# No-ops that bring TensorE's program to 768 instructions per chunk, with new orders, lags and PSUM banks, in a small language-model tower

**Trace summary.** The page is one execution under the profiler, slowest core; times in us unless marked ns, Lnnn a source line. Parts: engine busy times, 40 slices in busy tenths (PEclk is TensorE's granted clock), DMA queues, the critical chain, the costliest instruction groups (busy, mean ns, idle before and its releaser), DMA issues.

```text
span 561.7 us, 26421 instructions
## 1 busy us (share of the span) xinstructions
PE 504.3 (90%) x11850; PEld 470.8 (84%) x11850; DVE 420.4 (75%) x889; ACT 331.2 (59%) x650; POOL 335.4 (60%) x488
## 2 busy tenths in 40 slices
PE   2898989999899999999999999999999999978873
PEld 2697888888899988998888988889898888978863
DVE  2887678777877878877677778777787787857784
ACT  3466556675466667764556665566676556655541
POOL 4685666665766666666566567666666655434450
PEclk9999999999899999998899899999999999989998
DMA  6110000011110101111010111101011100000011
GB/s 196 29 46 25 22 13 14 20 40 41 41 40 23 34 30 38 41 40 42 21 35 27 40 42 41 41 21 37 26 41 40 41 23 22 22 21 14 30 40 56
DMA packets 14645, 20.46 MB, mean 36 GB/s; under 512 B 2372, under 2 KB 12486, under 8 KB 14534
## 3 DMA queue, kind: packets, MB, share of 16 engines
q0 software_dynamic: 3072, 8.43, 5.5%
q1 hardware_dynamic: 11462, 10.36, 5.5%
HBM read 10.39 MB, written 8.39 MB: 33 GB/s over the span
## 4 chain that ended last, share of the span: by engine, by line
PE 86%; issue 6%; DVE 3%; POOL 2%; ACT 1%; DMA 1%; DVEq 0%; POOLq 0%
PE ps L903 33%; PE ps L893 26%; PE ps L883 8%; PE ps L994 8%; PE ps L1009 8%; PE ps L985 2%; DMA row<-table,id_sb 1%; PE ps L924 1%; POOL row L304 1%; POOL ctx_lo L349 0%; ACT xn L456 0%; DVE base_lo L668 0%; POOL attention L366 0%; DMA id_sb<-ids 0%; DVE wq_lo L604 0%
## 5 line engine op out<-in xcount | busy, mean ns | idle before, releaser
L349 POOL TENSOR_TENSOR ctx_lo<-ctx_t,ctx_hi 128x512 fp32r<-128x512 f32 x32 | 41.2, 1289 | 112.0 <-ACT ctx_hi L479 112.0
L505 ACT ACTIVATE k_slots<-ps,k_bias,const_sb 128x256 f32<-128x256 f32 x128 | 61.8, 562 | 31.8 <-PE ps L893 31.6
L304 POOL DMA_INDIRECT row<-table,id_sb x64 | 64.8, 1012 | 17.3 <-issue 14.3
L366 POOL TENSOR_TENSOR attention<-probs,prob_inv 128x1024 f32<-128x1024 f32 x32 | 61.3, 1917 | 17.4 <-DVE prob_inv L756 17.2
L497 ACT ACTIVATE gate_exp<-gate_shift 128x16 f32<-128x16 f32 x32 | 6.9, 216 | 108.4 <-DVE gate_shift L779 108.4
L456 ACT ACTIVATE xn<-h,ln_shift,ln_rstd 128x256 f32<-128x256 f32 x128 | 69.5, 594 | 2.0 <-POOL ln_shift L336 1.4
L994 PE MATMUL ps<-k_slots,q_t 32*32 32x64 f32 x4096 | 52.8, 224 | 12.9 <-issue 12.8
L994 PEld LDWEIGHTS ps<-k_slots,q_t 32*32 32x32 f32 x4096 | 44.8, 103 | 17.8 <-issue 15.5
L738 DVE TENSOR_REDUCE score_max<-ps 128x32 f32<-128x1024 f32 x32 | 39.2, 1224 | 23.5 <-PE ps L994 21.8
L1009 PE MATMUL ps<-probs_t,v_sb 32*32 32x64 f32 x4096 | 48.9, 225 | 8.8 <-issue 7.7
L674 DVE TENSOR_TENSOR xn_lo<-ps,xn_hi 128x512 fp32r<-128x512 f32 x32 | 22.1, 690 | 46.0 <-ACT xn_hi L468 46.0
(11 more groups left out here) (124 smaller groups left out, 1829.0 us busy)
## 6 DMA issues: line engine op xcount, KB each, us to landing
out<-out_sb SPq DMA_DIRECT2D x32, 256.0 KB, 2.4
row<-table,id_sb POOLq DMA_INDIRECT x64, 2.9
out_sb<-w_exp SPq DMA_DIRECT2D x1, 256.0 KB, 2.6
out_sb<-w_proj SPq DMA_DIRECT2D x1, 256.0 KB, 3.4
h<-wo SPq DMA_DIRECT2D x1, 256.0 KB, 3.6
wf_sb<-we SPq DMA_DIRECT2D x1, 256.0 KB, 3.4
h<-wq SPq DMA_DIRECT2D x1, 256.0 KB, 3.4
h<-wk SPq DMA_DIRECT2D x1, 256.0 KB, 4.1
```

The lines of the kernel that those rows point to most:

```text
L304: pool.indirect_dma_start(row[c.quad][:, t, :], None, table, bass.IndirectOffsetOnAxis(id_sb[:, 2 * c.k + t:2 * c.k + t + 1], 0))\
L366: pool.tensor_tensor(attention[c.par][:, :, :], probs[c.par][:, :, :], prob_inv[c.par][:, :].unsqueeze(2).to_broadcast([128, 32, BLOCK]), ...
L505: last = act.activation(k_slots[c.par][:, a, s, :], ps_k[:, a, :], ACT.Identity, scale=in_slot[:, s:s + 1], bias=k_bias[:, s, a:a + 1])
```

**Timings so far.**

| | before |
|---|---|
| time, median of three | 568.57 us |
| profiled execution: its own time | 563.54 us |
| profiled execution: span | 561.7 us |
| TensorE matmul busy | 504.3 us (90%) |
| VectorE, ScalarE, GpSimd busy | 420.4, 331.2, 335.4 us |
| mean granted TensorE clock | 0.981 |
| chain that ended last | TensorE 86%, "issue" 6%, VectorE 3% |

**Reference program.**

```python
h = base = emb_table[token_ids]; dom = domain_map[token_ids]
for d in range(8):
    h = h + 0.1 * (base @ W_exp[d].T @ W_proj[d].T) * (dom == d)
x = layernorm(h)
q, k, v = x @ Wq.T + bq, x @ Wk.T + bk, x @ Wv.T + bv        # 16 heads of 16
h = h + softmax(q k.T / (4 exp(beta)) + bias) v @ Wo.T + bo  # 16 keys at most: causal, every 4th
x = layernorm(h)
h = h + (x @ We + be) * max(softmax(x @ Wg + bg))
```

**Change tried.** TensorE's program gets 26 no-ops ahead of its first step, and two in the middle of each of the seven products. All engines get a new order of stages within the step, most stages have new lags, most results have new PSUM banks, and the waits that guard the banks follow. The last lag is 12 and was 11.

```diff
-LAST_LAG = 11
+LAST_LAG = 12
-        ps_base_t, ps_xn1_t, ps_xn2_t = halves(7), halves(6), halves(4)
-        ps_dom, ps_expert, ps_tok = ps[:, 1, 0:CHUNK], halves(0), halves(5)
-        ps_k, ps_q, ps_v, ps_attn = halves(4), halves(7), halves(4), halves(5)
+        ps_base_t, ps_xn1_t, ps_xn2_t = halves(5), halves(6), halves(4)
+        ps_dom, ps_expert, ps_tok = ps[:, 6, 0:CHUNK], halves(7), halves(4)
+        ps_k, ps_q, ps_v, ps_attn = halves(5), halves(4), halves(7), halves(5)
...
-            def features_out(dst, weight, src_hi, src_lo, sem_done):
+            def features_out(dst, weight, src_hi, src_lo, sem_done, idle=0):
                 for m in range(HALVES):
+                    if m == 1:
+                        for _ in range(idle):
+                            pe.nop(hint="fill", nofuse=True)
...
-            def tokens_out(dst, weight, src_hi, src_lo, sem_done):
+            def tokens_out(dst, weight, src_hi, src_lo, sem_done, idle=0):
                 for t in range(2):
+                    if t == 1:
+                        for _ in range(idle):
+                            pe.nop(hint="fill", nofuse=True)
...
-                features_out(ps_q, parts_of["wq"], xn1_hi[c.par], xn1_lo[c.par], q_done)
+                features_out(ps_q, parts_of["wq"], xn1_hi[c.par], xn1_lo[c.par], q_done, idle=2)
...
+            for _ in range(26):
+                pe.nop(hint="fill", nofuse=True)
```

More of the change, by code:

```diff
@@ L165, in build_lm_tower @@
         ps_w_sum, ps_wo_bv = ps[0:1, 2, 0:DIM + N_EXP], ps[0:1, 2 + 1, 0:DIM]
-        ps_bo, ps_bf = ps[:, 2, 0:DIM], ps[:, 2 + 1, 0:DIM + N_EXP]
+        ps_bo, ps_bf = ps[:, 0, 0:DIM], ps[:, 0 + 1, 0:DIM + N_EXP]
         s_ids, s_consts, s_masks, s_wexp, s_wproj, s_qkvw, s_wo, s_wf, s_rows, s_columns = (
@@ L260, in step @@
             def step(chunk_of):
[L261 to L277, removed]
+                if (c := chunk_of(1)) is not None:
                     if c.k == 0:
@@ L282, in step @@
                         load_wo(c)
-                if (c := chunk_of(0)) is not None:
-                    if c.k == 0:
-                        load_mask(c)
+                if (c := chunk_of(10)) is not None:
+                    store(c)
                 if (c := chunk_of(2)) is not None:
@@ L288, in step @@
                         load_wf(c)
+                    if c.k == 0:
+                        load_qkv(c)
                 if (c := chunk_of(0)) is not None:
                     if c.k == 0:
-                        load_columns(c)
+                        load_ids(c)
+                    if c.k == 0:
+                        load_w_proj(c)
+                if (c := chunk_of(1)) is not None:
+                    if c.k == 0:
+                        load_columns(c)
+                    if c.k == 0:
+                        load_bias_rows(c)
+                if (c := chunk_of(0)) is not None:
+                    if c.k == 0:
+                        load_w_exp(c)
+                if (c := chunk_of(2)) is not None:
+                    if c.k == 0:
+                        load_mask(c)
             run_steps(step)
@@ L376, in step @@
             def step(chunk_of):
-                if (c := chunk_of(9)) is not None:
+                if (c := chunk_of(2)) is not None:
+                    gather(c)
+                if (c := chunk_of(3)) is not None:
+                    cast_domains(c)
+                if (c := chunk_of(8)) is not None:
                     add_output_bias(c)
-                if (c := chunk_of(3)) is not None:
-                    gather(c)
                 if (c := chunk_of(4)) is not None:
-                    cast_domains(c)
-                if (c := chunk_of(5)) is not None:
                     save_expert_lo(c)
[L385 to L388, removed]
                 if (c := chunk_of(10)) is not None:
                     save_ctx_lo(c)
+                if (c := chunk_of(11)) is not None:
+                    layernorm_scalars(1, c)
+                if (c := chunk_of(5)) is not None:
+                    layernorm_scalars(0, c)
+                if (c := chunk_of(8)) is not None:
+                    divide_probs(c)
                 if (c := chunk_of(1)) is not None:
@@ L393, in step @@
                         fill_scalars(c)
-                if (c := chunk_of(11)) is not None:
-                    layernorm_scalars(1, c)
             run_steps(step)
@@ L436, in round_wf @@
             def round_wf(c):
+                act.wait_ge(wf_folded, 1)
                 round_part("wf", wf_sb, "wf")
@@ L527, in step @@
             def step(chunk_of):
-                if (c := chunk_of(0)) is not None:
+                if (c := chunk_of(3)) is not None:
+                    if c.k == 0:
+                        round_wo(c)
+                if (c := chunk_of(7)) is not None:
+                    save_k(c)
+                if (c := chunk_of(8)) is not None:
+                    exponentials(c)
+                if (c := chunk_of(9)) is not None:
+                    save_ctx_even(c)
+                if (c := chunk_of(3)) is not None:
+                    if c.k == 0:
+                        round_qkv(c)
@@ new lines, in step @@
+                if (c := chunk_of(2)) is not None:
+                    if c.k == 0:
+                        round_w_proj(c)
+                if (c := chunk_of(3)) is not None:
+                    save_domains(c)
+                if (c := chunk_of(1)) is not None:
+                    if c.k == 0:
+                        scale_of_q(c)
+                if (c := chunk_of(7)) is not None:
+                    save_q(c)
+                    if c.k == 0:
+                        round_wf(c)
+                if (c := chunk_of(6)) is not None:
+                    save_xn1_hi(c)
@@ new lines, in step @@
+                if (c := chunk_of(2)) is not None:
+                    save_base_hi(c)
+                if (c := chunk_of(11)) is not None:
+                    normalise(1, c)
+                if (c := chunk_of(7)) is not None:
+                    save_v(c)
+                if (c := chunk_of(5)) is not None:
+                    normalise(0, c)
+                if (c := chunk_of(6)) is not None:
+                    if c.k == 0:
+                        save_output_bias(c)
+                if (c := chunk_of(9)) is not None:
+                    save_ctx_hi(c)
@@ L529, in step @@
+                if (c := chunk_of(11)) is not None:
+                    save_xn2_hi(c)
+                if (c := chunk_of(1)) is not None:
                     if c.k == 0:
                         round_w_exp(c)
[L531 to L549, removed]
-                    gate_exponentials(c)
-                if (c := chunk_of(2)) is not None:
-                    save_expert_hi(c)
@@ L553, in step @@
[L553 to L576, removed]
+                if (c := chunk_of(3)) is not None:
+                    save_expert_hi(c)
@@ L578, in _ @@
+                if (c := chunk_of(12)) is not None:
+                    gate_exponentials(c)
             run_steps(step)
@@ L657, in fold_feed_forward_bias @@
             def fold_feed_forward_bias(c):
+                dve.wait_ge(biases_spread, 1)
                 for a in range(HALVES):
@@ L809, in step @@
             def step(chunk_of):
-                if (c := chunk_of(4)) is not None:
+                if (c := chunk_of(9)) is not None:
+                    add_ctx_odd(c)
+                if (c := chunk_of(1)) is not None:
+                    if c.k == 0:
+                        split_w_exp(c)
+                if (c := chunk_of(5)) is not None:
                     if c.k == 0:
                         split_biases(c)
[L813 to L816, removed]
+                if (c := chunk_of(10)) is not None:
+                    second_residual(c)
+                if (c := chunk_of(3)) is not None:
+                    mask_experts(c)
+                if (c := chunk_of(6)) is not None:
+                    save_xn1_lo(c)
+                if (c := chunk_of(7)) is not None:
                     if c.k == 0:
                         split_wf(c)
[L819 to L823, removed]
                 if (c := chunk_of(2)) is not None:
-                    mask_experts(c)
-                if (c := chunk_of(7)) is not None:
-                    turn_probs(c)
+                    save_base_lo(c)
+                if (c := chunk_of(4)) is not None:
+                    first_residual(c)
                 if (c := chunk_of(10)) is not None:
[L829 to L833, removed]
+                    statistics(1, c)
                 if (c := chunk_of(0)) is not None:
@@ L837, in step @@
                 if (c := chunk_of(6)) is not None:
[L838 to L862, removed]
                     if c.k == 0:
@@ L865, in step @@
                 if (c := chunk_of(8)) is not None:
-                    second_residual(c)
-                if (c := chunk_of(5)) is not None:
+                    turn_probs(c)
```

(130 more changed lines are left out.)

**Estimate beforehand.** TensorE was taken to bound the steady part, losing time mostly to late instruction blocks. 568.57 us, minus 20 for gaps and clock, plus 1 for fill and drain, gave about 549 us, 8 times in 10 between 537 and 562 us.

**Effect.** Change in run time: -7.0%.

The changed kernel takes 529.19 us (median of four, 527.31 to 533.86), against 568.62 us for the kernel before in the same session: a ratio of 0.930, 95% interval 0.921 to 0.940. It is about 39 us faster, and faster than the forecast range of 537 to 562 us.

A forecast was written before the change was run, and what follows sets the result against it.

The forecast's parts named there:

- TensorE is the limit, and the time that it loses to nothing visible is the arrival of instructions: Steady part: TensorE busy 504.3 of 561.7 us; unnamed gaps, 12.8 us score and 7.7 us context product, read as late instruction blocks.
- The score or the context product still holds a block end, but near its beginning, behind long matmuls: With 768 instructions per chunk block ends stand still; one stays in either product, but can lie near its beginning.
- Of 28 us of gaps 12 stay: TensorE over all lines: of gaps of some 28 us, 12 us stay; with the clock, minus 20 us.
- 4 us of clock come back: TensorE: a gap can cost clock too (36 matmuls in 6.03 us, otherwise 4.50 us); 4 us come back.
- The no-ops are hidden between long matmuls: TensorE's program: the 14 no-ops per chunk stand between long matmuls and should be hidden.
- The new orders don't bind in the steady part, and filling and draining cost 1 us more: New orders leave DVE at 75%, so shouldn't bind; pipeline fill and a drain of one step more may cost 1 us.
- the term forecast at plus 1 us: Fill of the pipeline, with a first wait of 9.5 us, and a drain of one step more: may cost 1 us.
- The other side: misplaced blocks, near 600 us: Block ends where gaps are longest, about 1 us in two stages per chunk, 64 us for 28; slower given 0.06.

**Why the prediction was right in its cause and wrong in its size.**

The main cause of the gain is that TensorE's program is fetched in blocks of 256 instructions, that it waits where a block runs out before the next has landed, and that the change puts the block ends where this costs little, in every chunk alike: 0.25 us of gap per chunk on average, where it was 0.9 us. The changed kernel takes 529.2 us; with its no-ops taken out, and so with block ends that move by 14 instructions per chunk, 559.4 us; with the number of no-ops ahead of the first step changed from 26 to 220, and nothing else, 584.5 us. The kernel before took 566.9 to 568.7 us beside these. So with the new orders 30 of the 39 us hang on the no-ops and where they put the blocks. The second cause is the new orders themselves, which the forecast had put at nothing.

Point by point:

- *TensorE is the limit, and the time that it loses to nothing visible is the arrival of instructions.* Right. The gaps are multiples of 256 instructions apart, and moving the blocks moves them.
- *The score or the context product still holds a block end, but near its beginning, behind long matmuls.* Right in effect only. The score product holds one 192 of its 256 instructions in and the context product another 100 in. They cost little because the blocks that end there hold long matmuls too.
- *Of 28 us of gaps 12 stay.* Right in the sum: 28.4 us of TensorE's waits for nothing visible became 13.2 us. That is partly luck: 10 us of these are in the filling and draining of the pipeline, for whose gaps the forecast had no number; in the 20 steady chunks (5 to 24) 14.1 us became 3.2 us.
- *4 us of clock come back.* Right in the sum, and partly luck again. In the steady chunks the clock fell four times to the lower of its two levels for 3.4 us, at a cost of 1.54 us each (the time beyond the usual one for the same matmuls), 6.2 us; with the change, never. In the filling and draining it was low for longer than before. Over the whole run TensorE worked 19.8 us at the lower level and works 11.2 us, which at the same price is 4 us. Before each fall in the steady chunks the engine had stood still for about 0.8 to 1.5 us, but not every gap of that length was followed by a fall.
- *The no-ops are hidden between long matmuls.* Right: the shortest steady chunk took 14.73 us without and 14.71 us with them.
- *The new orders don't bind in the steady part, and filling and draining cost 1 us more.* This is the step that failed. The forecast asked only whether another engine would become the limit, and so gave the new orders a price of zero at best. In the two traced executions the span fell by 33.2 us; gaps (15.2 us) and clock (4 us) are what the forecast had them at, and some 14 us are left: the term forecast at plus 1 us came out at about minus 14 us. With each stage's median time, and the shortest score product so that no gap counts, a chunk took 15.09 us before and takes 14.71 us now: 0.38 us, 7.6 us over 20 chunks. Of the 0.38 us, 0.26 us lie between the start of the expert product and the next turn (1.70 to 1.44 us). What follows the steady chunks is 6.4 us shorter, 2.7 us of it gaps. The rest of the 14 us, some 2 us, is gaps that the list of waits counts short (see below). The changed kernel without its no-ops says the same: its trace has 6.5 us more gaps than the kernel before and some 7 us more lost to the clock, and is still 0.3 us shorter.
- *The other side: misplaced blocks, near 600 us.* The mechanism was real. Misplaced, the changed kernel took 584.5 us, some 6 us of it at the start.

The forecast's own sum, 568.57 - 20 + 1, is 549.6 us and was put down as 549. The medians lie 39 us apart and the traced executions 33 us; where the other 6 us come from no trace shows.

The 26.8 us of the 20 steady chunks add up from start to start of the matmuls: gaps of 18.0 us became 5.0 us, the lower clock's 6.2 us became nothing, and the chunks without either are 7.6 us shorter. The list of waits has only 14.1 and 3.2 us of gaps, because it counts from the modelled end of the matmul before, 0.22 us after its start, while in the score product the next one follows after 0.01 us.

What I had not seen at all is that placing and orders work together. The new orders without no-ops took 559.4 us, 7.5 us less than the kernel before. With the old orders, two no-ops in six of the seven products and others ahead of the first step made the kernel slower at two of the three places tried (574.3 and 577.6 us, 1.3% and 1.6%, the second with the block end in the score product just where the changed kernel has it) and gave 557.7 us, 11 us less, at the third. Both together give 39 us. At the third place a gap stayed in each chunk, because a transpose (a turn) into a PSUM bank had to wait until ScalarE had saved q of the same step. TensorE lost only some 0.2 us at that turn, but the next block was asked for 4.03 us after the current one had been entered. Exchanging the banks of q and k, so that the turn waits for the earlier k, brought the request to 2.52 us, removed the gap and gave 544.4 us, with 14.89 us per chunk against 14.96 us in the changed kernel. That the request was late because the turn held TensorE's own sequence of instructions back is the reading that this run was built on; the earlier request fits it, but nothing shows the sequence itself.

The Trainium skill (Runtime: NRT & Kernel Launch, Instruction fetch mechanics) says that crossing a boundary of 16 KiB costs one bump of a DMA tail, "mostly hidden". The runs agree for blocks of long matmuls and not for the 32x32 ones: the gaps were up to 2 us, and the place of the ends moved the time between 529.2 and 584.5 us.

Left open: what in a block sets off the request for the next (in the steady chunks it came between 0.5 us before a block was entered, by this count, and 5.5 us after), where the new orders' gain outside that turn comes from, and why the old orders with exchanged banks, equal in the steady part, lose 4 us before the 20 steady chunks and 11 us after them. In that run TensorE's waits for nothing visible were 6.9 us before these chunks and 11.7 us after them, against 2.6 and 7.4 us in the changed kernel, and it worked longer at the lower clock there (10.2 and 16.6 us against 3.4 and 7.8 us). Block ends that fall badly where chunks are shorter would do it, but no run moved these alone.

**What to carry to other kernels.**

When an engine's unrolled program has stretches of very short instructions and its gaps are put down to nothing visible, count instructions: gaps that lie multiples of 256 apart are block ends, and a block must hold more work than its fetch takes, here about 3 us from entry to use for the block that ends in the score product (an estimate from the changed kernel: 0.4 to 0.9 us to the request, 1.1 us on the queue, 1.3 to 1.6 us to the next matmul), and more where the request comes later. A fixed program length per iteration only helps once the offset is right, so try the offset alone, with the rest untouched. And a wait that seems to cost an engine nothing can still hold back its next block, so look at what shares a PSUM bank with an early stage before judging an order of stages by the engines' busy shares.

**What the runs showed of the hardware.**

- TensorE's instructions came in packets of 16,384 bytes that took 1.07 us on average on the queue (0.88 to 1.45 us in the steady part of the kernel before), and in its gaps the engine went on 1.2 to 1.6 us after the packet had landed, in all eight traces.
- The context and score products take 1.41 and 1.32 us for 256 instructions, less than one packet and that delay together. A block that holds little else left a gap in each of the 20 steady chunks of both kernels that had one there: with the old orders and 143 no-ops ahead of the first step, 23 waits in the expert, k and q products' line with 20.6 us in all, most of them where such a block ended in the k product; with the new orders and 220, 24 waits in the score product with 20.0 us.
- 194 more no-ops ahead of the first step stretched TensorE's first wait from 9.9 to 17.1 us; 112 no-ops in place of none did not (9.5 and 9.6 us), and 143 took it to 11.3 us.
